# Attention weights folded ahead of time, and a reordered start, in a routed-experts kernel

### Which function is being tuned?

```python
xn = layernorm(x)                    # x [2, 1024, 128]
x = x + attn(xn) + ffn(xn)           # both on the same normed tokens
...
# attn, on xn

q = jnp.einsum('btd,ed->bte', x, Wq)
k = jnp.einsum('btd,ed->bte', x, Wk)
v = jnp.einsum('btd,ed->bte', x, Wv)
scores = jnp.einsum('btd,bsd->bts', q, k) * scale
...
scores = scores * weights            # decay by distance, s after t
retrieved = jnp.einsum('bts,bsd->btd', scores, v)
out = jnp.einsum('btd,ed->bte', retrieved, Wo) * out_scale
...
# four expert layers, 16 experts shared by all of them
logits = xt @ router                 # router [128, 16], one for each layer
w, idx = max(softmax(logits)), argmax(softmax(logits))
out[token] = w * (silu(xt @ W1[idx]) @ W2[idx])
```

### What does the change do?

The three linear maps of the attention are folded. `x Wq^T (x Wk^T)^T` is `(x Wq^T Wk) x^T`, so one product of two 128x128 weights (`folded_weights`) replaces the key weights: the four key jobs go, and the scores take the transposed tokens `xT` where they took `kT`. `Wv` and `Wo` are multiplied together as well (`folded_values`), so the values come already projected, and the output step, which multiplied with `Wo`, only transposes. Eight attention jobs are left; ScalarE copies the first four out of PSUM and VectorE the others.

The order at the start changes with it. The small loads are split: `ld_small` now counts the four that tokens and logits need, and `ld_own` the four attention weights and the later routers, issued afterwards between ScalarE's first operations. TensorE begins with the tokens and the logits; the weights' products follow the first `second_T`. The attention jobs start ahead of expert 2 of the router work and are interleaved with it. GpSimd's distance table now waits for the second group of normed tokens.

```diff
-    QKV_BANKS = (0, 1)
+    ATTN_BANKS = (1, 0)
+    BY_ACT = 4
     ROUTER_BANKS = (5, 7)
-    QKV_FROM = 6
...
+        def job_part(n):
+
+            return n % (2 * HALF) // HALF, n // (2 * HALF) * HALF + n % HALF
+
+        def job_home(n):
+
+            of_values, g = job_part(n)
+            if not of_values:
+                return qT[:, g * 512:(g + 1) * 512]
+            return vtok[:, g * G:(g + 1) * G, :].rearrange("p t d -> p (t d)")
...
+            pool.wait_ge(layer_x, 2)
...
             first_stats(3)
-            dve.wait_ge(w_tr, 1)
-            dve.tensor_copy(wT[:, :, :].rearrange("p n d -> p (n d)"), PS[:, 5, :]).then_inc(w_ready, 1)
...
-            dve.wait_ge(ld_small, 16 * 9)
+            dve.wait_ge(ld_small, 16 * 4)
             dve.wait_ge(consts, 3)
             first_choose(0)
             first_scaled(2)
+            dve.wait_ge(w_tr, 1)
+            dve.tensor_copy(wT[:, 0::3, :], PS[:, 5, :].rearrange("p (n d) -> p n d", n=4)[:, 0::3, :]).then_inc(w_ready, 1)
...
-            later_router(4)
-            for e in range(QKV_FROM, E):
-                qkv(e - QKV_FROM)
-                if e % 2 == 0:
-                    later_router(e)
-                if e == QKV_FROM + 2:
+            for e in range(4, E, 2):
+                for n in (e - 1, e):
+                    if BY_ACT <= n < 2 * NG:
+                        attention_in(n)
+                later_router(e)
+                if e == 8:
                     tile_table(0)
             dve.wait_ge(ld_w1, 16)
             for c in range(STAGED_FIRST):
                 stage(0, c)
-            qkv(E - QKV_FROM)
-            qkv(E - QKV_FROM + 1)
...
-            for n, w in enumerate(("Wq", "Wk", "Wv", "Wo")):
-                act.dma_start(wraw[:, n, :], ins[f"L0_attn_{w}"][:, :]).then_inc(ld_small, 16)
             act.dma_start(rw0[:, 0:E], routers[0, :, :]).then_inc(ld_small, 16)
             act.dma_start(rw0[:, E:E + 1], ins["L0_attn_Wd"].rearrange("o d -> d o")).then_inc(ld_small, 16)
-            act.dma_start(rw[:, 0:L - 1, :], routers[1:L, :, :].rearrange("l d e -> d l e")).then_inc(ld_small, 16)
             act.dma_start(bd[:, :], ins["L0_attn_bd"].partition_broadcast(P)).then_inc(ld_small, 16)
             act.dma_start(oscale[:, :], ins["L0_attn_out_scale"].partition_broadcast(P)).then_inc(ld_small, 16)
+
+            def own_weights(n):
+                act.dma_start(wraw[:, n, :], ins["L0_attn_" + ("Wq", "Wk", "Wv", "Wo")[n]][:, :]).then_inc(ld_own, 16)
 
...
+            own_weights(0)
+            own_weights(1)
             first_root(0)
+            own_weights(2)
+            own_weights(3)
             first_root(1)
+            act.dma_start(rw[:, 0:L - 1, :], routers[1:L, :, :].rearrange("l d e -> d l e")).then_inc(ld_own, 16)
             tokens_T(0, 0)
             first_root(2)
-            second_T(0)
             tokens_T(0, 1)
             first_root(3)
             preload(ACT.Exp)
+            second_T(0)
+            first_exp(0)
             second_T(1)
-            first_exp(0)
-            second_T(2)
+            tokens_T(0, 2)
+            act.wait_ge(w_tr, 2)
+            act.activation(wT[:, 2, :], PS[:, ATTN_BANKS[0], 0:D], ACT.Copy).then_inc(w_ready, 1)
             later_router(1)
-            tokens_T(0, 2)
             first_exp(1)
-            second_T(3)
+            attention_in(0)
             tokens_T(0, 3)
-            second_T(4)
-            later_router(3)
-            second_T(5)
-            first_exp(2)
+            for e in range(2, 6):
+                second_T(e)
+                if e - 1 < BY_ACT:
+                    attention_in(e - 1)
+                if e == 3:
+                    first_exp(2)
+                elif e == 4:
+                    later_router(3)
...
-            def qkv(n):
-
-                if n < 2:
-                    pe.wait_ge(w_ready, 1)
+            def attention_in(n):
+
+                of_values, g = job_part(n)
+                if n == 0:
+                    pe.wait_ge(w_ready, 2)
+                    pe.wait_ge(xt_ready, 2)
+                elif n == 1:
                     pe.wait_ge(xt_ready, NG)
                 else:
-                    pe.wait_ge(qkv_ready, n - 1)
-                bank = PS[:, QKV_BANKS[n % 2], :]
-                g = n % NG
-                if n < 2 * NG:
-                    m = pe.matmul(bank, wT[:, n // NG, :], xT[:, g * 512:(g + 1) * 512], start=True, stop=True)
+                    pe.wait_ge(attn_ready, n - 1)
+                bank = PS[:, ATTN_BANKS[n % 2], :]
+                if not of_values:
+                    m = pe.matmul(bank, wT[:, 0, :], xT[:, g * 512:(g + 1) * 512], start=True, stop=True)
                 else:
                     for t in range(G):
                         m = pe.matmul(bank[:, t * P:(t + 1) * P], xT[:, (g * G + t) * P:(g * G + t + 1) * P],
                                       wT[:, 2, :], start=True, stop=True)
-                m.then_inc(qkv_mm, 1)
+                m.then_inc(attn_mm, 1)
 
...
-                pe.matmul(PS[:, 3 - n % 2, 0:w], kT[:, (b * TB + j) * P:(b * TB + j + 1) * P], qT[:, b * S + a:b * S + a + w],
+                pe.matmul(PS[:, 3 - n % 2, 0:w], xT[:, (b * TB + j) * P:(b * TB + j + 1) * P], qT[:, b * S + a:b * S + a + w],
...
-                    m = pe.matmul(PS[:, 7, t * P:(t + 1) * P], retT[:, (u % 2 * HB + t) * P:(u % 2 * HB + t + 1) * P],
-                                  wT[:, 3, :], start=True, stop=True)
+                    m = pe.transpose(PS[:, 7, t * P:(t + 1) * P], retT[:, (u % 2 * HB + t) * P:(u % 2 * HB + t + 1) * P], ident[:, :])
...
+            def folded_weights():
+
+                pe.wait_ge(ld_own, 16 * 5)
+                pe.matmul(PS[:, 5, 0:D], wraw[:, 0, :], wraw[:, 1, :], start=True, stop=True)
+                pe.transpose(PS[:, 5, 3 * D:4 * D], wraw[:, 3, :], ident[:, :]).then_inc(w_tr, 1)
+
+            def folded_values():
+
+                pe.wait_ge(w_ready, 1)
+                pe.wait_ge(xt_ready, 2)
+                pe.matmul(PS[:, ATTN_BANKS[0], 0:D], wraw[:, 2, :], wT[:, 3, :], start=True, stop=True).then_inc(w_tr, 1)
+
             pe.wait_ge(consts, 1)
-            pe.wait_ge(ld_small, 16 * 9)
-            for n in range(4):
-                m = pe.transpose(PS[:, 5, n * P:(n + 1) * P], wraw[:, n, :], ident[:, :])
-            m.then_inc(w_tr, 1)
             tokens_T(0, 0)
+            pe.wait_ge(ld_small, 16 * 4)
+            logits(0)
+            tokens_T(0, 1)
             second_T(0)
-            tokens_T(0, 1)
-            logits(0)
-            second_T(1)
+            folded_weights()
             pe.wait_ge(consts, 3)
-            second_routers(0)
             first_ranks(0)
             logits(1)
-            second_T(2)
+            second_T(1)
+            second_routers(0)
+            tokens_T(0, 2)
+            folded_values()
             second_routers(1)
-            tokens_T(0, 2)
             first_ranks(1)
-            second_T(3)
-            second_routers(2)
+            attention_in(0)
             tokens_T(0, 3)
-            second_T(4)
-            second_routers(3)
             logits(2)
-            second_T(5)
-            second_routers(4)
-            first_ranks(2)
-            for e in range(QKV_FROM, E):
+            for e in range(2, 6):
                 second_T(e)
-                second_routers(e - 1)
-                qkv(e - QKV_FROM)
-                if e == QKV_FROM + 2:
+                attention_in(e - 1)
+                second_routers(e)
+                if e == 2:
+                    first_ranks(2)
+            for e in range(6, E):
+                second_T(e)
+                if e > 6:
+                    second_routers(e - 1)
+                if e - 1 < 2 * NG:
+                    attention_in(e - 1)
+                if e == 8:
                     tile_row(0)
             second_routers(E - 1)
-            qkv(E - QKV_FROM)
-            qkv(E - QKV_FROM + 1)
-            pe.wait_ge(qkv_ready, 3 * NG)
+            pe.wait_ge(attn_ready, 2 * NG)
```

More of the change, by code:

```diff
@@ L358, in build @@
         ld_small = sem("ld_small")
+        ld_own = sem("ld_own")
         ld_w1 = sem("ld_w1")
@@ L405, in build @@
         ln_std = sem("ln_std")
-        qkv_mm = sem("qkv_mm")
-        qkv_ready = sem("qkv_ready")
+        attn_mm = sem("attn_mm")
+        attn_ready = sem("attn_ready")
         score_mm = sem("score_mm")
@@ L526, in step_cols, with token_bank @@
             return h * HB * P, min(HB * P, (j + 1 - h * HB) * P)
+        def token_bank(k, g):
+            return g % 2 if k or g < 2 else 0
+        def job_part(n):
[5 more added lines that the diff above has]
+            return vtok[:, g * G:(g + 1) * G, :].rearrange("p t d -> p (t d)")
         x_tiles = x_in.rearrange("b (t p) d -> p (b t) d", p=P)
@@ L654, in _ @@
             for t in range(G):
-                sp.dma_start(ebias[32 * t:32 * t + E1, t, :], ins["L1_ffn_expert_b"][:, :]).then_inc(ld_ebias, 16)
```

(28 more changed lines are left out.)

1 line of the change is left out of this document (removed).

### Where does the old version spend its time?

One profiled execution on the slowest core, in us unless ns is written; L12 is line 12 of the kernel. 1 busy time (PEld: TensorE's weight loads), 2 busy tenths in 40 slices (PEclk: granted clock), 3 DMA queues, 4 the chain that ended last, 5 costly groups with the idle time before them and its releaser, 6 DMA issues.

```text
span 653.0 us, 14371 instructions
## 1 busy us (share of the span) xinstructions
PE 566.2 (87%) x4639; PEld 479.6 (73%) x4639; DVE 475.1 (73%) x1380; ACT 427.5 (65%) x1032; POOL 383.4 (59%) x434
## 2 busy tenths in 40 slices
PE   0889999999999899989999589876965977798896
PEld 0767999769995899959997357744744755586785
DVE  6655458865688457874312699799999999997946
ACT  1563567746675467645686688978877887786443
POOL 5354045710475025734555323786999999998984
PEclk9989999999999999979999698968979887989999
DMA  8944553136321653125322000000000000000002
GB/s 291 346 149 47 161 120 66 55 58 166 74 65 46 92 147 65 54 55 74 71 53 77 23 1 2 1 2 1 1 0 2 1 1 1 1 2 1 3 2 66
DMA packets 104122, 39.85 MB, mean 61 GB/s; under 512 B 85906, under 2 KB 96178, under 8 KB 103922
## 3 DMA queue, kind: packets, MB, share of 16 engines
q1 hardware_dynamic: 98018, 29.34, 19.9%
q0 software_dynamic: 4480, 9.30, 4.2%
q10 hardware_dynamic: 1552, 0.30, 0.2%
HBM read 20.32 MB, written 18.59 MB: 60 GB/s over the span
## 4 chain that ended last, share of the span: by engine, by line
PE 51%; POOL 21%; DVE 18%; ACT 4%; issue 3%; DMA 2%; ACTq 1%; POOLq 0%; DVEq 0%; SPq 0%
PE PS L2332 17%; PE PS L2317 16%; POOL W1s L864 9%; DVE W2s L1403 4%; POOL wT L784 4%; PE PS L2270 2%; PE PS L2233 2%; POOL two_planes L786 2%; POOL slotbuf L788 2%; DMA oscale<-in_L_attn_out_scale_dram 2%; PE PS L2260 1%; ACT W1s L1948 1%; POOL hbuf L790 1%; POOL two_planes L789 1%; PE PS L2670 1%
## 5 line engine op out<-in xcount | busy, mean ns | idle before, releaser
L748 POOL DMA_INDIRECT sorted_x<-xrow,pos x93 | 90.9, 977 | 134.6 <-DVE pos L1216 107.8
L2332 PE MATMUL PS<-W2s,hbuf 128*128 x992 | 139.3, 284 | 0.0
L2317 PE MATMUL PS<-hbuf,swt 128*128 128x128 f32 x992 | 131.7, 276 | 1.0 <-DVE hbuf L1281 0.9
L2332 PEld LDWEIGHTS PS<-W2s,hbuf 128*128 128x128 f32 x992 | 126.7, 191 | 0.5
L2317 PEld LDWEIGHTS PS<-hbuf,swt 128*128 128x128 f32 x992 | 120.9, 192 | 1.6 <-issue 0.9
L1733 ACT ACTIVATE hbuf<-PS 128x512 f32<-128x512 f32 x124 | 73.2, 590 | 45.6 <-PE PS L2317 44.4
L1741 ACT ACTIVATE xrow<-PS,tags 128x144 f32<-128x144 f32 (+1 forms) x124 | 46.9, 378 | 41.8 <-PE PS L2332 39.6
L1948 ACT ACTIVATE W1s<-W1s,ab 128x128 f32<-128x128 f32 x168 | 51.3, 393 | 15.4 <-DVE W1s L1551 15.3
L2509 PE MATMUL PS<-ewT,xT 128*128 128x512 f32 x64 | 38.6, 734 | 21.0 <-ACT W2s L1999 21.0
L864 POOL TENSOR_TENSOR W1s<-W1s,kT 128x1024 f32<-128x1024 f32 x22 | 52.4, 2388 | 7.0 <-DVE W1s L1551 5.8
L753 POOL DMA_INDIRECT results<-xrow,pos x31 | 31.2, 1007 | 37.1 <-ACT xrow L1741 25.1
(11 more groups left out here) (419 smaller groups left out, 1324.4 us busy)
## 6 DMA issues: line engine op xcount, KB each, us to landing
hbuf<-sorted_x SPq DMA_DIRECT2D x224, 32.0 KB
sorted_x<-slotbuf SPq DMA_DIRECT2D x9, 520.0 KB, 2.9
W1s<-in_L_ffn_W_dram SPq DMA_DIRECT2D x1, 4096.0 KB, 20.6
sorted_x<-slotbuf SPq DMA_DIRECT2D x1, 2015.0 KB, 11.2
sorted_x<-xrow,pos POOLq DMA_INDIRECT x109, 2.4
sorted_x<-slotbuf SPq DMA_DIRECT2D x3, 455.0 KB, 2.8
xres<-in_L_attn_x_dram SPq DMA_DIRECT2D x4, 256.0 KB, 4.1
xrow<-results SPq DMA_DIRECT2D x4, 256.0 KB, 4.1
```

The costliest lines, as they stand in the source:

```text
L748: pool.indirect_dma_start(xs_dram[l + 1][:, :], bass.IndirectOffsetOnAxis(ap=pos[:, t:t + 1], axis=0), xrow[:, t % NR, 0:XW], None).then_i ...
L2317: m = pe.matmul(PS[:, 2 + n, f * P:(f + 1) * P], w1st[:, (c - 1) % WB, f * P:(f + 1) * P], xring[:, (c - 1) % R, :], start=True, stop=True)
L2332: m = pe.matmul(PS[:, 4 + n, 0:w], hTs[:, n, f * P:(f + 1) * P], W2s[:, f * YW:f * YW + (E - 1) * NF + w][:, bass.ds(w2, w)], start=(f == ...
```

### How long did it take before?

| what | value |
|---|---|
| median of 3 runs | 655.72 us (652.77 to 656.79) |
| the profiled execution: its time, its span | 655.12 us, 653.0 us |
| TensorE matmuls busy over the span | 566.2 us (87%) |
| VectorE, ScalarE, GpSimd busy | 475.1, 427.5, 383.4 us |
| first matmul of the program | 15.0 us |
| VectorE writes normed tokens for the first time | 7.4 us |
| TensorE busy, 15 to 36 us and 36 to 64 us | 16.43 of 21 us, 26.98 of 28 us |
| first pair of sorted tiles requested from HBM | 51.8 us |
| TensorE busy in 64 to 185 us (first layer and on) | 119.31 of 121 us |
| granted TensorE clock, mean | 0.945 of full |

### Did it help?

The kernel now needs 1.3% less time.

The changed kernel took 646.0 us (median of 4 runs, 644.19 to 647.92) against 654.76 us (4 runs, 652.77 to 656.79) for the kernel before on the same chip: a ratio of 0.9866, 95% interval 0.9821 to 0.9912, or 5.8 to 11.7 us less. The profiled execution took 645.17 us, with a span of 643.4 us.

A forecast was written before the change was run, and what follows sets the result against it. The prediction took TensorE to bound the kernel up to the first expert tile, with the start's saving kept to the end. It summed 3.6 + 3 + 1.5, about 8 us, to 647.5 us, range 643 to 652.

The forecast's parts named there:

- Key jobs, 3.6 us expected: TensorE's full stretch before the first expert tile: four key jobs of 0.89 us each are removed, saving 3.6 us.
- The late load lands at about 19 us and TensorE stops for it: Start: the routers' load, issued last near 9 us, takes 9.99 us; TensorE stops at the weights' product until about 19.
- About 3 us of the earlier start are left, since 4 us of work are done when the load lands at 19 us: Start: TensorE begins at perhaps 10 us instead of 15; of those 5 us about 3 us count.
- The routing chain runs 5 us ahead and the rows come earlier: Before the first tile: routing runs some 5 us ahead; scattered rows come earlier and don't bound a start near 57.5.
- Filling gaps is worth about what the waits of the copies cost, nothing in sum: 15 to 36 us: earlier attention jobs fill some of TensorE's 4.6 us idle; waits for folded values' copies eat about as much.
- The output step saves 1.5 us on the path: After the first tile: 22 products of 128 columns become transposes, about 0.11 us each, 2.4 us, of which 1.5 on the path.
- The first tile waits for rows and the kernel gets slower: Router load lands only at about 30 us, first ranks 5 us later, rows too: 659 us; chance of slower 0.05.

### Why was the prediction right?

The prediction was 647.5 us, a gain of 8 us, against 646.0 us measured (655.7 us before, by the runs it had; 8.8 us less on the same chip). The main cause is the start: the first tile of the first expert layer begins at 57.9 us instead of 64.1 us, because TensorE begins at 7.6 us instead of 15.0 us and has four jobs of 0.89 us less to do. With the key jobs alone dropped the first tile came 2.9 us earlier, and the rest of the change brought 3.3 us more. This is 6.2 us, where the prediction had 3.6 + 3 = 6.6 us; the other 2.6 us of the gain (3.4 us between the two profiled executions) lie behind the first tile, and their cause is open.

The size of the start was in part luck. In TensorE's own time the 6.2 us are 7.4 us of earlier start, less 1.65 us of more idle time, plus 0.45 us of less busy time. Two terms of about 3 us that the prediction put at nothing cancel in this. TensorE stopped for 4.8 us for the last late load and yet was idle for only 1.65 us more, so elsewhere 3.1 us of idle time went, in gaps that were filled or that a slower TensorE doesn't have. And its busy time fell by 0.45 us, not by the 3.6 us of the jobs, since TensorE ran at the lower rate until about 26 us (about 18.6 us before): eight products for one group's logits took 1.72 us at 19 us into the changed kernel, and 0.85 us at 19 us into the kernel before.

- **Key jobs, 3.6 us expected.** Right, slightly high. With the key jobs alone dropped from the kernel before, the first tile came 2.9 us earlier, though TensorE began 0.5 us later there, and the ratio was 0.9921 (0.9894 to 0.9949).
- **The late load lands at about 19 us and TensorE stops for it.** Right: it landed at 17.83 us. Two errors met in this: the load was issued at 6.3 us and not at 9 us, and took 11.55 us and not 9.99 us. Where it landed 2.0 us later the first tile was 1.7 us later. The prediction took the load's time from another load issued late (9.99 us) and not from the same load issued early (5.4 us), and this was the right row to use.
- **About 3 us of the earlier start are left, since 4 us of work are done when the load lands at 19 us.** The step doesn't follow: TensorE in the kernel before starts at 15.0 us and has also done 4 us of work by 19 us. In the traces, when the load landed at 17.83 us, TensorE had done 4.7 us of work in the new order and 2.8 us in the old one, both at the lower rate, so it was 1.9 us ahead. That start and order together still brought 3.3 us is owed to less idle time in the gaps too. With the start held back until the load had landed, at 18.3 us, the first tile came 4.6 us later than in the changed kernel; that shows that the early start matters, and not that it is worth 3 us against a start at 15.0 us, which was not run.
- **The routing chain runs 5 us ahead and the rows come earlier.** Wrong. The last positions were written at 38.6 us (38.7 us before) and rows asked for at 51.7 us (51.8 us before), because VectorE waited 2.4 us for an exponential that ScalarE had behind four copies. It cost nothing: with the exponential moved ahead the rows were asked for at 49.7 us, and the first tile stayed at 58.3 us.
- **Filling gaps is worth about what the waits of the copies cost, nothing in sum.** Wrong, and the greatest omission. With the attention jobs put back behind expert 6, the first tile came at 67.7 us instead of 57.9, and the kernel took 654.26 us, a ratio of 0.9967 to the kernel before. TensorE had gaps of 0.67 us there, one an expert, and was granted a clock of 0.50 to 0.54 of full from 30 to 46 us; eight products took 2.02 us instead of 0.87. Of the 9.8 us, 7.3 us are TensorE's longer busy time for the same work, 1.8 us more idle time, and 0.6 us a later start. Five useless products in those gaps brought the clock back to 1.00 and the first tile to 62.3 us, though they take 4.4 us themselves. The kernel before lost little in this way (granted clock 0.71 from 34 to 38 us and 0.87 from 38 to 42 us), so the change had little of it to win back. What the filling did was to keep a loss away that the new order would otherwise have had.
- **The output step saves 1.5 us on the path.** Over-sized. TensorE's work in it fell from 6.0 to 3.4 us, but with full products put back in the changed kernel, the part behind the first tile took 585.7 us against 585.5 us. Layer by layer the saving is 0 to 1 us, and isn't settled closer.
- **The first tile waits for rows and the kernel gets slower** (the strongest way to the other side). It didn't come about: no run, with rows asked for between 46.2 and 56.3 us, had a first tile that waited for them.

Open is where the gain behind the first tile comes from. That part took 588.9 us in the one profiled execution of the kernel before, and 584.0 to 587.8 us in those of all thirteen kernels without key jobs. The totals agree that something is gained there: with the attention jobs put back behind expert 6 the first tile came 3.6 us later than before, and still the whole took 0.5 to 3.7 us less than before. (The place of the first tile is from one execution each.) The output step isn't it, by the run above. Scores that read the transposed tokens instead of keys are left as a candidate; no run changes them alone. The granted clock of the third layer gives no pattern (0.96 before, 0.96 in the changed kernel, 1.00 with the key jobs alone dropped). The later start of GpSimd's distance table wasn't run by itself either.

### What carries over to other kernels?

When work is moved to an earlier place, look at what the engine's own queue does in the gaps around it: in this kernel a matmul engine with a gap of 0.67 us in every round fell to half its clock, and small jobs in the gaps were worth more than their own time. When an engine starts earlier, look also at how long it stays at its lower rate: here that took back nearly all that the dropped jobs had freed. When a start waits for a row of loads, look at which is issued last (here it set the start in both orders); put the wait, not only the load, behind work that doesn't need it. And judge a change in one stage by when the next stage begins: the time of one kernel varied by 3.7 us between executions (644.19 to 647.92 us, the changed kernel). What the totals then show beyond that stage has a cause of its own, to be looked for separately.

### What did the runs show of the hardware?

- With the attention jobs put back behind expert 6, TensorE's granted clock fell to 0.50 of full, 1.2 GHz, at about 30 us, and stayed there with no gap over 0.7 us from 18 us on, and one of 0.7 us in each round of about 3.6 us; it came back at about 47 us, when jobs of 512 columns stood beside the transposes.
- The column of the granted clock reads 1.00 from 8 to 26 us in the changed kernel, while four transposes take 0.85 to 1.09 us there and 0.44 us after 35 us. The durations, not the column, show the lower level in that first stretch. With useless products from 1.75 us on, the first four transposes took 0.66 us instead of 1.09 us.
- The lower rate lasted for 3.6 us from TensorE's first matmul in the kernel before, whose first 4.6 us have no gap, and for 19 us in the changed kernel, with gaps of 0.8 and 4.8 us. With the start held back to 18.3 us, and so with the gap of 0.8 us alone, it lasted for almost 11 us.
- A load of 24 KB or of 64 KB issued at about 6 us, with the DMA engines at a share of 1.0, took 11.2 to 13.3 us where it was the last of the late loads; the same 24 KB issued at 3.2 us took 5.4 us.
